# Output products ahead of the value products, projection halves beside the first score copy, and the last row sums in four pieces

**Trace summary.** The page is one execution under the profiler, slowest core; times in us unless marked ns, Lnnn a source line. Parts: engine busy times, 40 slices in busy tenths (PEclk is TensorE's granted clock), DMA queues, the critical chain, the costliest instruction groups (busy, mean ns, idle before and its releaser), DMA issues. The chain is left out here.

```text
span 2736.0 us, 32998 instructions
## 1 busy us (share of the span) xinstructions
PE 2584.3 (94%) x10841; PEld 1851.4 (68%) x10841; DVE 2153.8 (79%) x3078; ACT 1661.7 (61%) x1914; POOL 1614.8 (59%) x1109
## 2 busy tenths in 40 slices
PE   7887999899999999999999999999999999996998
PEld 2334777676777777777767776776777677764877
DVE  6767665688888888887888888888888888886365
ACT  2324332577667766776777677677767766774155
POOL 2533899266555655665665566556656655666466
PEclk9998999999999999999999999999999999998999
DMA  2002556276767766776677676677666776674722
GB/s 71 0 0 82 162 162 170 59 152 145 153 133 149 154 142 141 146 151 129 147 154 150 136 152 147 132 150 148 142 136 151 156 146 135 134 149 89 254 67 57
DMA packets 185273, 358.00 MB, mean 131 GB/s; under 512 B 61758, under 2 KB 117297, under 8 KB 176786
## 3 DMA queue, kind: packets, MB, share of 16 engines
q0 software_dynamic: 57408, 205.43, 39.7%
q1 hardware_dynamic: 127698, 150.48, 18.5%
HBM read 64.95 MB, written 27.55 MB: 34 GB/s over the span
## 5 line engine op out<-in xcount | busy, mean ns | idle before, releaser
L2127 POOL TENSOR_TENSOR at_p_lo<-at_prob,at_p_hi 128x1024 fp32r<-128x1024 f32 x256 | 623.4, 2435 | 479.9 <-ACT at_p_hi L1896 473.0
L1882 ACT ACTIVATE at_prob<-at_psum_s 128x1024 f32<-128x1024 f32 x512 | 522.1, 1020 | 433.9 <-PE at_psum_s L883 433.9
L1977 DVE TENSOR_TENSOR at_top<-at_psum_s,at_top 128x512 f32<-128x512 f32 x960 | 662.4, 690 | 152.6 <-ACT at_prob L1882 123.5
L1964 DVE TENSOR_TENSOR at_prob<-at_prob,at_psum_m 128x1024 f32<-128x1024 f32 x512 | 604.3, 1211 | 8.0 <-PE at_psum_m L1784 8.0
L1888 ACT ACTIVATE at_prob<-at_prob 128x1024 f32<-128x1024 f32 x512 | 537.9, 1051 | 25.5 <-DVE at_prob L1964 24.3
L1796 PE MATMUL at_psum_o<-at_prob,at_v 128*128 128x512 f32 x1024 | 488.7, 600 | 36.4 <-DVE at_oT_lo L2016 32.6
L2148 POOL DMA_DIRECT2D at_sums<-at_prob x378 | 330.4, 949 | 276.7 <-DMA at_sums<-at_prob 230.4
L881 PE MATMUL at_psum_s<-at_q_hi,sw_gate_up_hi 128*128 128x512 f32 x1024 | 408.4, 399 | 9.8 <-DVE sw_gate_up_lo L1956 4.9
L882 PE MATMUL at_psum_s<-at_q_lo,sw_gate_up_hi 128*128 128x512 f32 x1024 | 400.0, 391 | 0.0
L883 PE MATMUL at_psum_s<-at_q_hi,sw_gate_up_lo 128*128 128x512 f32 x1024 | 399.6, 390 | 0.0
L1796 PEld LDWEIGHTS at_psum_o<-at_prob,at_v 128*128 128x128 f32 x1024 | 186.3, 190 | 192.9 <-issue 118.8
(11 more groups left out here) (351 smaller groups left out, 4555.8 us busy)
## 6 DMA issues: line engine op xcount, KB each, us to landing
at_sums<-at_prob POOLq DMA_DIRECT2D x378, 512.0 KB, 5.3
at_sums<-at_prob SPq DMA_DIRECT2D x63, 1024.0 KB, 4.9
ef_gate_up<-in_ef_gate_up SPq DMA_DIRECT2D x8, 1024.0 KB, 14.0
at_wq_split<-lf_pieces SPq DMA_DIRECT2D x8, 512.0 KB, 3.0
at_wk_split<-lf_pieces SPq DMA_DIRECT2D x8, 512.0 KB, 4.1
at_wv_split<-lf_pieces SPq DMA_DIRECT2D x8, 512.0 KB, 3.0
at_wo_split<-lf_pieces SPq DMA_DIRECT2D x8, 512.0 KB, 4.0
ef_down<-in_ef_down SPq DMA_DIRECT2D x8, 512.0 KB, 13.3
```

The source lines that it names most:

```text
L1882: nc.scalar.activation(pair(u, c, half), psum_s[:, 2 * half:2 * half + 2, :], ACT.Copy).then_inc(kept, 1)
L1964: nc.vector.tensor_tensor(part, part, psum_m[:].unsqueeze(1).to_broadcast([P, 2, BT]), ALU.subtract).then_inc(shifted, 1)
L1977: nc.vector.tensor_tensor(top[:, u % 2, :], psum_s[:, t, :], top[:, u % 2, :], ALU.max).then_inc(maxed, 1)
L2127: nc.gpsimd.tensor_tensor(p_lo[:, at, :], part, p_hi[:, at, :].bitcast(F32), ALU.subtract).then_inc(p_lo_ready, 1)
```

**Timings so far.**

- Time, median of 3: 2742.91 us
- Profiled execution, its own time: 2737.83 us
- Its span: 2736.0 us
- Granted TensorE clock, mean: 0.987
- TensorE busy: 2584.3 us (94%)
- VectorE busy: 2153.8 us (79%)
- ScalarE busy: 1661.7 us (61%)
- GpSimd busy: 1614.8 us (59%)
- TensorE busy from 1100 to 1500 us: 390.68 of 400 us

**Task.**

```python
q = _mxfp4_matmul(x, wq_codes, wq_scales) + bq
k = _mxfp4_matmul(x, wk_codes, wk_scales) + bk
v = _mxfp4_matmul(x, wv_codes, wv_scales) + bv
...
scores = jnp.einsum('bqhd,bkhd->bhqk', q, k) / jnp.sqrt(jnp.float32(HEAD_DIM))
attn = jax.nn.softmax(scores, axis=-1)
out = jnp.einsum('bhqk,bkhd->bqhd', attn, v).reshape(B, S, NUM_HEADS * HEAD_DIM)
return _mxfp4_matmul(out, wo_codes, wo_scales) + bo
```

**Change tried.** On TensorE the output products of unit u-3 are issued ahead of the value products in step 1 of every unit, where they stood behind them. On ScalarE the high part of the next queries is made ahead of the first score copy of step 3, and the high part of keys between the first and second score half, where both stood later. On VectorE the low part of the queries is made ahead of the previous sums' transpose and the row maximum. The adds of the last unit's row sums, in one run before, stand in pieces in three steps. The list `jobs` is as it was.

```diff
@@ -1843,16 +1843,12 @@
                             project(1, 0, s + 1)
                         if u % NB == NB - 1 and u < U - 1:
                             project(1, u // NB + 1, c)
-                        if u == U + 1:
-                            for half in outputs(u, c):
-                                project_out(u - 3, half)
+                        for half in outputs(u, c):
+                            project_out(u - 3, half)
                         if 0 <= pu < U:
                             weigh(pu, pc)
                         if c == 0 and 1 <= u <= U:
                             spread_top(u - 1)
-                        if u <= U:
-                            for half in outputs(u, c):
-                                project_out(u - 3, half)
                         if (u, c) == (U + 1, 2):
                             turn_last_sums()
                         if s >= LAST_OUT:
@@ -1922,6 +1918,8 @@
                         eu, ec = divmod(s - SUB, CH)
                         if c == 2 and 2 <= u < U + 2:
                             out_hi(u - 2)
+                        if c == 3 and u + 1 < U:
+                            project_hi(0, *divmod(u + 1, NB))
                         for half in range(2):
                             if u < U:
                                 keep(u, c, half)
@@ -1929,12 +1927,10 @@
                                 exp(eu, ec, half)
                                 if half == 0:
                                     split_hi(eu, ec)
-                            if c == 3 and half == 0 and u + 1 < U:
-                                project_hi(0, *divmod(u + 1, NB))
-                        if s < 3:
-                            project_hi(1, 0, s + 1)
-                        if u % NB == NB - 1 and u < U - 1:
-                            project_hi(1, u // NB + 1, c)
+                            if half == 0 and s < 3:
+                                project_hi(1, 0, s + 1)
+                            if half == 0 and u % NB == NB - 1 and u < U - 1:
+                                project_hi(1, u // NB + 1, c)
                         g, pairs = values(s)
                         for n in pairs:
                             take_v_hi(g, n)
@@ -2043,22 +2039,24 @@
                                                            v_hi[:, at, :].bitcast(F32), ALU.subtract)
                         made.then_inc(w_free, 1)
 
-                    def last_sums():
+                    def last_sums(c):
 
                         u, n = U - 1, KT * U
                         dve.wait_ge(w_ready, jobs["turn", u] + 1)
-                        for c in range(CH):
-                            for half in range(2):
-                                k = 2 * c + half
-                                dve.wait_ge(exp_done, 2 * u * CH + max(k, 1) + 1)
-                                if k > 1:
-                                    dve.wait_ge(maxed, n + k - 1)
-                                if k:
-                                    nc.vector.tensor_tensor(top[:], pair(u, 0, 0) if k == 1 else top[:], pair(u, c, half),
-                                                            ALU.add).then_inc(maxed, 1)
-                        dve.wait_ge(maxed, n + 2 * CH - 1)
-                        dve.wait_ge(row_sums, 4 * (u - 1) + 1)
-                        nc.vector.tensor_tensor(acc[:], top[:, 0], top[:, 1], ALU.add).then_inc(folded, 1)
+                        for half in range(2):
+                            k = 2 * c + half
+                            dve.wait_ge(exp_done, 2 * u * CH + max(k, 1) + 1)
+                            if k == 1:
+                                dve.wait_ge(row_sums, 4 * (u - 1) + 2)
+                            if k > 1:
+                                dve.wait_ge(maxed, n + k - 1)
+                            if k:
+                                nc.vector.tensor_tensor(top[:], pair(u, 0, 0) if k == 1 else top[:], pair(u, c, half),
+                                                        ALU.add).then_inc(maxed, 1)
+                        if c == CH - 1:
+                            dve.wait_ge(maxed, n + 2 * CH - 1)
+                            dve.wait_ge(row_sums, 4 * (u - 1) + 1)
+                            nc.vector.tensor_tensor(acc[:], top[:, 0], top[:, 1], ALU.add).then_inc(folded, 1)
 
                     first_norm.statistics(dve, LAST)
                     first_norm.invert(dve, LAST)
@@ -2078,14 +2076,14 @@
                             out_lo(u - 2)
                         if 0 <= eu < U:
                             shift(eu, ec, 1)
+                        if c == 3 and u + 1 < U:
+                            project_lo(0, *divmod(u + 1, NB))
                         if c == 3 and 2 <= u < U + 1:
                             sum_groups(u - 2)
                         if u < U:
                             largest(u, c, 0)
                         if c == 0 and 1 <= u <= U:
                             row_max(u - 1)
-                        if c == 3 and u + 1 < U:
-                            project_lo(0, *divmod(u + 1, NB))
                         if u < U:
                             largest(u, c, 1)
                         if s < 3:
@@ -2108,8 +2106,10 @@
                             norm.statistics(dve, 0)
                         if s == NORM + 2:
                             norm.invert(dve, 0)
-                        if s == U * CH + SUB:
-                            last_sums()
+                        if s == U * CH + 3:
+                            last_sums(0)
+                        if 1 <= s - U * CH - 2 < CH:
+                            last_sums(s - U * CH - 2)
                         if s == U * CH + SUB + 1:
                             norm.take_lo(dve, 0, norm_psum)
                             dve.wait_ge(w_free, jobs["out", U - NB + 1, 1] + 1)
```

**After the run.** Slower: a run takes 2.6% more time than it did.

The kernel after the change takes 2815.08 us (median; 2809.55 to 2815.78) against 2741.68 us for the kernel before in the same comparison: a ratio of 1.0263, interval 1.0244 to 1.0282. It is 73.4 us slower; the two profiled spans, 2813.2 and 2736.0 us, differ by 77.2 us.

A forecast was written before the change was run, and what follows sets the result against it. TensorE was taken to set the time, busy 390.68 of 400 us between 1100 and 1500 us. The terms summed as 2743 + 52 - 13 - 6 = 2776 us; the forecast was 2774 us, 8 in 10 between 2748 and 2792.

The forecast's parts named there:

- The main cause: Last unit of each head: the second output half takes the bank of the keys' block just projected; +52 us over 15 units.
- The stop itself: Keys' step in 15 units: TensorE stands still 3.9 us and the step ends about 3.5 us later; +52 us.
- The step that failed first: Last unit of each head: after standing still, TensorE does the second half and 3.1 us of value products; no clock term.
- The second step that failed: Keys' high part (0.68 us) delays a score copy in the 15 units' keys' step; no term for the first unit.
- The queries' half: Next unit's scores wait for at_q_lo 33 times, 18.5 us in all; 13 us of it gained, so -13 us.
- The waits for the output's low part: Output products in ordinary units: the waits for at_oT_lo stay, as VectorE gets to its adds no sooner; no gain counted.
- The last row sums: Tail: seven adds of about 1.8 us each, spread into VectorE's idle time, less a delay to the last shift; -6 us.
- The rival forecast, 2722 us: Keys' step: the stall is absorbed, later at_oT_lo waits vanish, only gains stand; 2722 us; any faster result given 0.10.

**Why the direction was right and the size was wrong.**

The forecast was 2774 us, between 2748 and 2792; the kernel takes 2815.08 us. The main cause of the loss is the one forecast. Two terms were not in the sum: the slower clock behind the stops, 29.5 us, and a longer first unit, 11.6 us. They make 41.1 us together, and the forecast missed by 41; the errors of the other terms nearly cancel.

**The main cause: the second output half waits for the bank of the keys' block.** In the last unit of each head a block of keys is projected into one of two shared PSUM banks right before the output halves. The second half needs that bank again, and VectorE frees it only behind the maximum of that step's scores. With the value products in between, the wait was at most 0.17 us; with the halves ahead of them TensorE stands still 3.37 us in 13 of 15 units and 3.65 us in two. Moving the output halves alone took 2802.88 us against 2742.45; the whole change without that move took 2740.95 us; and the whole change with it kept in 47 units and undone only in the 15 with keys took 2740.97 us. So the cause is the move, and only in those 15 units.

**The stop itself: right in its cost.** The prediction said that TensorE would stand still 3.9 us and the step would end about 3.5 us later, 52 us in 15 units. The stop measured 3.37 us in 13 units and 3.65 in the two others, one of which is the step that the prediction was worked out on. In the two units whose clock did not fall the unit grew by 3.47 us.

**The step that failed first: no price for the clock behind the stop.** The prediction took the matmuls behind the stop at their old durations. In 13 of 15 units the granted clock was 0.50 in part of what followed (2.50 us of 1498.70 to 1501.20, a set of four value products 3.15 us in place of 1.88), and those units grew by 4.9 to 6.4 us. The 15 units together grew by 81.6 us; less 15 times 3.47, that leaves 29.5 us for the clock. TensorE's busy time tells the same. For the same 138 matmuls it was busy 32.7 to 32.8 us in each of these units before, 32.8 us in the two whose clock did not fall, and 34.2 to 35.8 us in the other 13. This term is more than half of the 52 us forecast for the stops. The Trainium skill, page "TensorE: Matmul & The Clock Gate", section "Part 1: The HAM clock gate (the "warmup" mystery)", states that the clock has two states, half and full, set by how busy the engine has been. The stretches of this trace at 0.50 and 1.00 agree with the two states.

**The second step that failed: the first unit was not looked at.** The prediction counted the keys' high part between the two score copies (0.68 us) only as a delay of the stop in the 15 units with keys. There the delay is small: with the output halves back in their place these units were 5.6 us longer together, 0.37 us each. But the first head's keys are projected during steps 0 to 2, where there is no exponential yet to fill ScalarE's time. In the kernel after, ScalarE's timeline there reads (start us, us):

```profile
501.42 1.02 ACT L1878 ACTIVATE at_prob<-at_psum_s 128x1024 f32<-128x1024 f32 x1 [4.17 <-PE at_psum_s L883]
505.70 0.69 ACT L1868 ACTIVATE sw_gate_up_hi<-at_psum_w,at_cols 128x512 fp32r<-128x512 f32 x1 [3.25 <-PE at_psum_w L883]
506.28 1.02 ACT L1878 ACTIVATE at_prob<-at_psum_s 128x1024 f32<-128x1024 f32 x1
```

and in the kernel before:

```profile
497.99 1.03 ACT L1882 ACTIVATE at_prob<-at_psum_s 128x1024 f32<-128x1024 f32 x1 [1.71 <-PE at_psum_s L883]
499.36 1.03 ACT L1882 ACTIVATE at_prob<-at_psum_s 128x1024 f32<-128x1024 f32 x1 [0.33 <-PE at_psum_s L883]
500.75 0.69 ACT L1872 ACTIVATE sw_gate_up_hi<-at_psum_w,at_cols 128x512 fp32r<-128x512 f32 x1 [0.37 <-PE at_psum_w L883]
```

The second pair's scores come before the projection on TensorE, but their copy now waits on ScalarE until the projection is done: it begins at 506.28, some 2.3 us behind the last of those scores (503.31, 0.63 us), where before it began at 499.36, right behind them (498.93, 0.39 us). The maximum follows the copy, the keys' low part follows the maximum, and the next scores wait for it. The clock falls here too: it was 0.67 from 500 to 510 us, against 1.00 before. From first scores to first transpose it took 42.7 us against 31.2; 6.5 of these 11.6 us are TensorE's longer busy time (33.5 against 27.0 us for the same 140 matmuls), so here slower matmuls are more than half of it. With this placement undone for the first head's keys alone the stretch took 30.5 us, and the kernel 2800.77 us in place of 2815.08.

**The queries' half: right.** Making the next queries' high and low part sooner was expected to give 13 of the 18.5 us that the scores waited for them. The 33 waits are gone. All of them lay in the 47 units that project no keys, and these are 13.2 us shorter together (12.9 to 13.5 in the trial kernels that keep this part, with the outputs ahead or behind); with the output halves moved alone they kept their length. The part was not tried by itself: that it makes the gain follows from the other parts not acting in these units, or costing nothing there.

**The waits for the output's low part: right.** They were said to stay, and did: 32.6 us before, 32.1 us after, 40 times each.

**The last row sums: half of what was expected.** Forecast -6 us, and the stretch behind the last unit but one is 3.2 us shorter (1.8 to 3.6 us in the three trial kernels that keep this part, and 2.6 us longer in the one that has only the output halves moved, so this size is not sharp). TensorE's wait for them fell from 10.9 to 4.2 us, but the adds now stand ahead of the last shifts. VectorE at the end of attention, kernel after, and two stretches of GpSimd beside it (start us, us):

```profile
2564.81 1.78 DVE L2054 TENSOR_TENSOR at_top<-at_prob 128x1024 f32<-128x1024 f32 x1
2566.73 4.51 DVE L2054 TENSOR_TENSOR at_top<-at_top,at_prob 128x1024 f32<-128x1024 f32 x2
2571.16 2.35 DVE L1960 TENSOR_TENSOR at_prob<-at_prob,at_psum_m 128x1024 f32<-128x1024 f32 x2
2573.42 4.64 DVE L2054 TENSOR_TENSOR at_top<-at_top,at_prob 128x1024 f32<-128x1024 f32 x2
...
2563.17 5.66 POOL L2127 TENSOR_TENSOR at_p_lo<-at_prob,at_p_hi 128x1024 fp32r<-128x1024 f32 x2
2574.63 2.35 POOL L2127 TENSOR_TENSOR at_p_lo<-at_prob,at_p_hi 128x1024 fp32r<-128x1024 f32 x1 [5.80 <-DVE at_top L2054]
```

TensorE's waits there, whole span:

```profile
PE at_psum_o L881 <- POOL at_p_lo L2127: 7.0, 1, 7.0
...
PE at_psum_o L1796 <- ACT at_prob L1884: 2.0, 1, 2.0
```

Three adds, about 6.3 us, hold up the last two shifts, and TensorE has a new wait of 2.0 us for the last probabilities. The three trial kernels that keep this part have it too (1.8 to 2.3 us), the kernel before and the one with only the output halves moved do not. The wait for the low probabilities also grew, from 3.6 to 7.0 us, but the adds are not the reason: the GpSimd instruction that ends it began at 2563.17, ahead of the first add, and the wait is 7.9 us with the output halves moved alone, 4.0 us with them back and the adds as they are here, and 6.7 us with them back only in the 15 units with keys. So it goes with the output halves, which in the last units no longer stand in that gap; it ends only some 0.6 us later than before, measured from the transposes of the last unit but one.

**The rival forecast, 2722 us, is refuted.** It held that the stop would be absorbed, as the waits for the output's low part would vanish. They stayed at 32.1 us, and each of the 15 units grew by at least 3.47 us. TensorE was busy 390.68 of 400 us between 1100 and 1500 us before, and 378.62 after: with so little slack before, it had nowhere to take a stop back from.

The sum over the profiled spans: 0.4 (attention starts later) + 11.6 + 81.6 - 13.2 - 3.2 = 77.2 us, which is the whole difference.

**What to carry to other kernels.**

When buffers go round in a fixed order, what stands between a write and the next claim of the same buffer is the time its reader has; before moving a product forward, look in each kind of step at which job's buffer it claims and when that reader comes up in its own engine's order. A stop of a saturated TensorE of some 3 us is worth more than its length: here the clock behind it cost another 29.5 us on 52. And a placement that is free where the engine has other work can make it wait where that work is missing, at the start of a pipeline: price the first rounds by themselves.

**What the runs showed of the hardware.**

The granted clock did not follow the stop's length alone. In the kernel after it stayed at 1.00 behind two stops of 3.37 us and fell at eleven of the same length. With the output halves moved alone, the clock fell at 6 of the 13 stops of 2.99 us and at both of 3.27 us. With the first head's keys made as before, four of the 15 units escaped the fall, and the same sum leaves 22.9 us for the clock (74.9 less 15 times 3.47). Such a term is best given as a range, here 12.9 us (59.1 less 15 times 3.08) with the output halves moved alone and 29.5 us in the kernel after. One fall in the kernel after cost 1.4 to 1.7 us in five units and 2.6 to 2.9 us in the eight where the clock stayed at 0.50 longer: in one of those it was 0.50 both from 857.10 to 859.80 and from 859.90 to 862.90 us.

VectorE's adds of 128x1024 floats were said to take about 1.8 us each, from six that took 10.95 us in one run. That is an average of unlike ones (ns: least, middle, most; kernel after):

```profile
L2054 DVE TENSOR_TENSOR at_top<-at_top,at_prob x6: 1220/1409/3323, 2566.7 to 2581.5; 128x1024 f32<-128x1024 f32 x6
```

In the two pairs above, the add that ran with GpSimd idle took 1.22 us each time. The other one took 3.18 and 3.32 us: it started while GpSimd was making low probabilities, and ended 1.08 us after GpSimd had. In the kernel before, the six took 1.23 to 2.13 us, and the only one with GpSimd idle was the one of 1.23. So the slow adds go with GpSimd's work at the same time; that is read from the traces, and no run took that work away.
